# Cross attention on 8 cores: first loads issued in turn, first keys by 250 columns, low splits on VectorE

### What is the reference?

```python
Q = (hidden_states @ Wq.T + bq).reshape(B, L, NH, HD)      # B=32, L=56, NH=32, HD=16
K = (vision_features @ Wk.T + bk).reshape(B, Vn, NH, HD)   # Vn=1500, H=512
Vv = (vision_features @ Wv.T + bv).reshape(B, Vn, NH, HD)
scores = jnp.einsum('blhd,bvhd->bhlv', Q, K) / np.sqrt(HD).astype(np.float32)
mask = (attention_mask != 0)[:, None, None, :]
scores = jnp.where(mask, scores, -jnp.inf)
attn = jax.nn.softmax(scores, axis=-1)
ctx = jnp.einsum('bhlv,bvhd->blhd', attn, Vv).reshape(B, L, H)
attn_out = ctx @ Wo.T + bo
x = hidden_states + attn_out
mu = jnp.mean(x, axis=-1, keepdims=True)
var = jnp.mean(jnp.square(x - mu), axis=-1, keepdims=True)
return (x - mu) / jnp.sqrt(var + 1e-05) * ln_g + ln_b
```

### Which lines change?

The first loads wait for one another: each is issued when the one two places ahead has landed, and the loads of wv (first half) and of the constants come ahead of piece 3. The first step's keys are projected piece by piece, 250 columns at a time, in the order k0 k1 k2 v0 k3 v1 k4 k5 q v2. All six first low splits are on VectorE. The mask is staged in another part of `v_sb`, in 6 strips of 250. The orders on ScalarE and VectorE follow.

```diff
--- before.py
+++ after.py
@@ -115,7 +115,7 @@
         at += KT * D
         wv_raw = stage[:, at:at + KT * D].rearrange("p (h k n) -> p h k n", h=2, k=KT)
         v_flat = v_sb[:, :, :].rearrange("p c n -> p (c n)")
-        mask_bias = v_flat[0:B, 3 * D:3 * D + S]
+        mask_bias = v_sb[0:B, 0:6, DH:DH + S // 6]
         mask_i = mask_bias.bitcast(I32)
         c_stage = v_flat[:, 6 * D:6 * D + NR * KT * SP_].rearrange("p (r k n) -> p r k n", r=NR, k=KT)
         q_raw = att
@@ -204,8 +204,10 @@
 
         LAST = T - 1
 
-
-        LO_V = (0, 1, 3, 5)
+        def low_split(b, i):
+            if b == 0:
+                return c_lo_ready_v, i + 1
+            return c_lo_ready, (b - 1) * NP + i + 1
 
 
         def piece(b, i):
@@ -215,13 +217,6 @@
             if b == 0:
                 return (stage_loaded[i - NR], 16) if i >= NR else (raw_loaded[i], 16)
             return raw_loaded[i % NR], (2 * b + i // NR) * 16
-
-        def low_split(b, i):
-            if b == 0:
-                if i in LO_V:
-                    return c_lo_ready_v, LO_V.index(i) + 1
-                return c_lo_ready, (2, 4).index(i) + 1
-            return c_lo_ready, 2 + (b - 1) * NP + i + 1
 
 
         def parts(t):
@@ -277,21 +272,30 @@
             load_piece(0, 1)
             sp.wait_ge(wk_loaded[0], 16)
             load_piece(0, 2)
+            sp.wait_ge(*piece_loaded(0, 0))
+            sp.dma_start(wv_raw[:, 0], wvT[:, 0]).then_inc(wv_loaded[0], 16)
+            sp.wait_ge(*piece_loaded(0, 1))
+            sp.dma_start(const_sb[:, :], constants).then_inc(consts_loaded, 16)
             load_piece(0, 3)
-            sp.dma_start(const_sb[:, :], constants).then_inc(consts_loaded, 16)
-            sp.dma_start(wv_raw[:, 0], wvT[:, 0]).then_inc(wv_loaded[0], 16)
+            sp.wait_ge(*piece_loaded(0, 2))
             load_piece(0, 4)
+            sp.wait_ge(wv_loaded[0], 16)
             load_piece(0, 5)
-            sp.dma_start(mask_i, maskT).then_inc(mask_loaded, 16)
+            sp.dma_start(mask_i, maskT.rearrange("b (c n) -> b c n", c=6)).then_inc(mask_loaded, 16)
+            sp.wait_ge(*piece_loaded(0, 3))
             sp.dma_start(x_raw, xT).then_inc(x_loaded, 16)
+            sp.wait_ge(*piece_loaded(0, 4))
             sp.dma_start(wq_raw, wqT.rearrange("p (k n) -> p k n", k=KT)).then_inc(wq_loaded, 16)
+            sp.wait_ge(*piece_loaded(0, 5))
             sp.dma_start(wk_raw[:, 1:NG], wkT[:, 1:NG]).then_inc(wk_loaded[1], 16)
             sp.dma_start(wv_raw[:, 1], wvT[:, 1]).then_inc(wv_loaded[1], 16)
             sp.wait_ge(mask_ready, 1)
             sp.wait_ge(rows_set, 1)
-            sp.dma_start(kk[100:100 + B, 0].bitcast(F32), mask_bias).then_inc(mask_loaded, 16)
+            sp.dma_start(kk[100:100 + B, 0].bitcast(F32).rearrange("b (c n) -> b c n", c=6),
+                         mask_bias).then_inc(mask_loaded, 16)
             for j in range(NJ):
-                sp.dma_start(kk[KR:KR + 1, j].bitcast(F32), mask_bias[0:1]).then_inc(mask_row_loaded[j], 16)
+                sp.dma_start(kk[KR:KR + 1, j].bitcast(F32).rearrange("b (c n) -> b c n", c=6),
+                             mask_bias[0:1]).then_inc(mask_row_loaded[j], 16)
             sp.wait_ge(mask_loaded, 32)
             for j in range(NJ):
                 load_keys(0, j)
@@ -482,29 +486,32 @@
                 if g == NG - 1:
                     mm.then_inc(out_done, 1)
 
-            def project_first_k(q):
-
-                for i in (2 * q, 2 * q + 1):
-                    pe.wait_ge(c_hi_ready, i + 1)
+            def project_first_k(i):
+
+                q, half = divmod(i, 2)
+                pe.wait_ge(c_hi_ready, i + 1)
                 pe.wait_ge(wk_lo_ready, 1)
-                if bank_taken(0, "k", q):
+                if half == 0 and bank_taken(0, "k", q):
                     pe.wait_ge(*bank_taken(0, "k", q))
-                bank = part_bank(0, "k", q)[:, 0:SQ]
-                keys = slice(q * SQ, (q + 1) * SQ)
+                bank = part_bank(0, "k", q)[:, half * SP_:(half + 1) * SP_]
+                keys = slice(i * SP_, (i + 1) * SP_)
                 for k in range(KT):
                     nc.tensor.matmul(bank, wk_hi[:, 0, k], c_hi[:, k, keys], start=(k == 0), stop=False)
                     nc.tensor.matmul(bank, wk_lo[:, 0, k], c_hi[:, k, keys], start=False, stop=False)
-                for i in (2 * q, 2 * q + 1):
-                    pe.wait_ge(*low_split(0, i))
+                pe.wait_ge(*low_split(0, i))
                 for k in range(KT):
                     mm = nc.tensor.matmul(bank, wk_hi[:, 0, k], c_lo[:, k, keys], start=False, stop=(k == KT - 1))
-                mm.then_inc(kproj_done, 1)
+                if half:
+                    mm.then_inc(kproj_done, 1)
 
             project_first_k(0)
             project_first_k(1)
+            project_first_k(2)
             project_v(0, 0, 8)
-            project_first_k(2)
+            project_first_k(3)
             project_v(0, 8, 16)
+            project_first_k(4)
+            project_first_k(5)
             project_q()
             project_v(0, 16, 24)
 
@@ -690,14 +697,13 @@
                 act.wait_ge(vproj_done, t * NV + n + 1)
                 if t >= NG and g % 2 == 0 and n == 0:
                     act.wait_ge(pv_done, t - 2)
-                if t == 0 and n == 1:
-
+                if t == 1 and n == 0:
+
+                    act.wait_ge(c_lo_ready_v, NP)
+                if t == 2 and n == 0:
                     act.wait_ge(mask_loaded, 32)
                     for j in range(NJ):
                         act.wait_ge(mask_row_loaded[j], 16)
-                if t == 1 and n == 0:
-                    act.wait_ge(c_lo_ready, 2)
-                    act.wait_ge(c_lo_ready_v, len(LO_V))
                 c = (g % 2) * 2 * NV + 2 * n
                 half = slice((g // 2) * DH, (g // 2 + 1) * DH)
                 nc.scalar.copy(v_sb[0:SC, c:c + 2, half], part_bank(t, "v", n)[0:SC, :].rearrange(
@@ -733,17 +739,17 @@
             split_hi(0, 0)
             split_hi(0, 1)
             split_hi(0, 2)
-            split_hi(0, 3)
+            split_wv_hi(0)
             act.wait_ge(consts_loaded, 16)
             evict_k_hi(0, 0)
-            split_wv_hi(0)
+            split_hi(0, 3)
             split_hi(0, 4)
-            evict_k_hi(0, 1)
             split_hi(0, 5)
             evict_v(0, 0)
+            evict_k_hi(0, 1)
+            evict_v(0, 1)
+            split_wk_hi(1)
             evict_k_hi(0, 2)
-            split_wk_hi(1)
-            evict_v(0, 1)
             for g in range(NG):
                 act.wait_ge(q_raw_ready, g + 1)
                 nc.scalar.copy(q_nat[:, 0, g], q_raw[:, g].rearrange("p (b l) -> p b l", b=B)).then_inc(q_hi_ready, 1)
@@ -913,14 +919,16 @@
             split_wk_lo(0)
             split_lo(0)
             split_lo(1)
-            split_lo(3)
-            dve.wait_ge(consts_loaded, 16)
-            evict_k_lo(0, 0)
+            split_lo(2)
             dve.wait_ge(wv_hi_ready, 1)
             nc.vector.tensor_tensor(wv_lo[:, 0], wv_raw[:, 0], wv_hi[:, 0].bitcast(F32),
                                     ALU.subtract).then_inc(wv_lo_ready, 1)
+            dve.wait_ge(consts_loaded, 16)
+            evict_k_lo(0, 0)
+            split_lo(3)
+            split_lo(4)
+            split_lo(5)
             evict_k_lo(0, 1)
-            split_lo(5)
             dve.wait_ge(mask_loaded, 16)
             nc.vector.tensor_scalar(mask_bias, mask_i, 0, MASKED, ALU.is_equal, ALU.mult).then_inc(mask_ready, 1)
             nc.vector.tensor_copy(ident_r[:, :], ident[:, 0:PW]).then_inc(ident_ready, 1)
@@ -1039,8 +1047,6 @@
             nc.gpsimd.memset(qt[KR:KR + 3, :, :, :, :].bitcast(F32), 1.0)
             nc.gpsimd.memset(kk[KR:KR + 3, :, :].bitcast(F32), -1.0).then_inc(rows_set, 1)
             pool.wait_ge(rows_set, 1)
-            split_lo(0, 2)
-            split_lo(0, 4)
             pool.wait_ge(consts_loaded, 16)
             query_blocks(0)
             pool.wait_ge(wv_hi_ready, 2)
```

### What did one profiled run look like?

One profiled execution on the slowest core, in us unless ns is written; L12 is line 12 of the kernel. 1 busy time (PEld: TensorE's weight loads), 2 busy tenths in 40 slices (PEclk: granted clock), 3 DMA queues, 4 the chain that ended last, 5 costly groups with the idle time before them and its releaser, 6 DMA issues.

```text
span 497.4 us, 10536 instructions; the slowest of 8 cores (489.4 to 497.4 us)
## 1 busy us (share of the span) xinstructions
PE 470.6 (95%) x4468; PEld 417.5 (84%) x4468; DVE 368.8 (74%) x405; ACT 204.4 (41%) x396; POOL 78.1 (16%) x54
## 2 busy tenths in 40 slices
PE   1999999999999999999899999999899999999992
PEld 1798889898898989898798989989698998988770
DVE  2554877797778777797677778787766978788675
ACT  3554434454443333455333443355333333443340
POOL 4303000145000000053100000044200000100412
PEclk9999999999999999999999999999899999999996
DMA  7975624548066523549057441749138470717201
GB/s 235 307 162 157 140 48 86 119 127 196 1 142 171 127 61 71 129 116 199 15 112 203 85 103 32 168 101 192 38 70 196 110 165 2 163 24 156 53 1 37
DMA packets 20478, 57.44 MB, mean 115 GB/s; under 512 B 9352, under 2 KB 9480, under 8 KB 20176
## 3 DMA queue, kind: packets, MB, share of 16 engines
q1 hardware_dynamic: 20432, 56.78, 48.9%
HBM read 18.28 MB, written 0.46 MB: 38 GB/s over the span
## 4 chain that ended last, share of the span: by engine, by line
PE 84%; DMA 7%; DVE 5%; issue 1%; SPq 1%; ACT 1%; ACTq 0%; DVEq 0%
PE ps_keys L420 15%; PE ps_rows L400 8%; PE ps_o L437 8%; PE ps_v L380 6%; PE ps_v L381 5%; PE ps_v L382 5%; PE ps_k L356 5%; PE ps_k L358 5%; PE ps_k L357 5%; DMA kk_sb<-k_hi_sb 4%; PE ps_k L380 3%; PE ps_k L381 3%; PE ps_k L382 3%; PE ps_v L356 2%; DVE m_raw_sb L866 2%; PE ps_v L358 2%
## 5 line engine op out<-in xcount | busy, mean ns | idle before, releaser
L866 DVE TENSOR_REDUCE m_raw_sb<-ps_rows 112x1 f32<-112x1500 f32 x64 | 110.1, 1720 | 85.4 <-PE ps_rows L400 85.4
L878 DVE TENSOR_REDUCE p_sum_sb<-p_ring_sb 125x112 f32<-125x1344 f32 x61 | 156.0, 2557 | 0.0
L719 ACT ACTIVATE p_ring_sb<-ps_keys 125x448 f32<-125x448 f32 x192 | 97.6, 545 | 78.2 <-PE ps_keys L420 78.1
L420 PEld LDWEIGHTS ps_keys<-qt_sb,kk_sb 99*125 99x125 f32 x768 | 98.7, 188 | 14.2 <-ACT p_ring_sb L719 7.9
L420 PE MATMUL ps_keys<-qt_sb,kk_sb 99*125 99x112 f32 x768 | 101.0, 267 | 4.7 <-ACT p_ring_sb L719 4.7
L380 PE MATMUL ps_v<-wv_hi_sb,c_hi_sb 128*125 128x256 f32 x248 | 73.4, 296 | 0.0
L381 PE MATMUL ps_v<-wv_lo_sb,c_hi_sb 128*125 128x256 f32 x248 | 69.8, 282 | 0.0
L382 PE MATMUL ps_v<-wv_hi_sb,c_lo_sb 128*125 128x256 f32 x248 | 69.7, 281 | 0.0
L1034 POOL TENSOR_TENSOR qt_sb<-q_sb,const_sb 96x448 fp32r<-96x448 f32 x16 | 14.9, 931 | 295.8 <-PE ps_keys L420 279.4
L709 ACT CAST qt_sb<-ps_rows 3x112 fp32r<-3x112 f32 x64 | 15.3, 240 | 98.5 <-PE ps_rows L406 98.4
L400 PE MATMUL ps_rows<-kk_sb,qt_sb 97*112 97x500 f32 x192 | 55.6, 397 | 0.0
(11 more groups left out here) (104 smaller groups left out, 632.0 us busy)
## 6 DMA issues: line engine op xcount, KB each, us to landing
kk_sb<-k_hi_sb SPq DMA_DIRECT2D x128, 187.5 KB, 3.4
kk_sb<-k_lo_sb SPq DMA_DIRECT2D x64, 187.5 KB, 3.3
raw_sb<-ctxT SPq DMA_DIRECT2D x21, 500.0 KB, 6.4
v_sb_sb<-ctxT SPq DMA_DIRECT2D x3, 500.0 KB, 10.7
p_ring_sb<-wvT SPq DMA_DIRECT2D x2, 512.0 KB, 13.2
p_ring_sb<-wqT SPq DMA_DIRECT2D x1, 1024.0 KB, 14.9
wo_out_sb<-woT SPq DMA_DIRECT2D x1, 1024.0 KB, 6.2
q_sb<-q_nat_sb SPq DMA_DIRECT2D x36, 28.0 KB, 2.1
```

What stands on the lines that cost most here:

```text
L420: mm = nc.tensor.matmul(ps_keys[n % 2][0:SC, c * PW:(c + 1) * PW], kk[0:KR + 3, j, at:at + SC], q, start=True, stop=True)
L719: nc.scalar.activation(p_ring[0:SC, u % NPR, i * SH:(i + 1) * SH], ps_keys[n % 2][0:SC, 0:SH * PW].rearrange("p (c n) -> p c n", c=SH), AC ...
L866: nc.vector.tensor_reduce(m, ps_rows[0:PW, :, 0:SQ], AX.XY, ALU.max).then_inc(raw_max_ready, 1)
L878: nc.vector.tensor_reduce(p_sum[0:SC, t % 2, j], p_ring[0:SC, u % NPR].rearrange("p c n -> p n c"), AX.X, ALU.add).then_inc(sum_ready, 1)
```

### What were the times without the change?

| | |
|---|---|
| median of 3 runs | 496.16 us (495.65 to 496.38) |
| the profiled execution's own time | 499.21 us |
| its span, slowest core (all cores 489.4 to 497.4) | 497.4 us |
| TensorE matmul busy | 470.6 us (95%) |
| VectorE busy | 368.8 us (74%) |
| ScalarE busy | 204.4 us (41%) |
| GpSimd busy | 78.1 us (16%) |
| mean granted TensorE clock of the slowest core | 0.987 |

### What happened to the run time?

New time over old: 1.0093, so slower.

The changed kernel takes 502.07 us (median of 5, 499.93 to 508.99) against 496.16 us (495.31 to 497.74) of the kernel before. The ratio is 1.0093, 95% interval 1.0057 to 1.0129: slower by 0.9%, where 0.4% faster was forecast. The ratios, and the medians over cores in the table further down, leave out executions over 1.5% above the fastest: here the two of 508.30 us (the profiled one) and 508.99 us, in which single cores are slow and no die as a whole. The profile is therefore read core by core, and by medians over its cores.

What follows compares the result with a forecast made beforehand. The prediction took TensorE to bound the kernel, so only its prologue idle time was open to gain: 1.1 + 0.8 + 0.8 - 0.5 = 2.2 us off 496.16 gives 494.0 us, range 491.8 to 496.0 us.

Steps and rivals of the forecast that it cites:

- The first product 1.9 us sooner: Prologue, TensorE's first idle time: one cast fewer (1.1 us) and piece 0 landing sooner (0.8 us) together take off 1.9 us.
- only one cast to wait for: Before the first product: with keys by 250 columns it needs only one cast, so starts about 1.1 us sooner.
- Piece 0 lands 0.8 us sooner: First loads: pacing takes constants, wv and pieces 3 to 5 out of the way, an estimated 0.8 us.
- Whatever is gained there should carry through to the end: From prologue to kernel end: time gained where TensorE stands idle in the prologue should shorten the whole kernel.
- The later loads of wq and wk have slack, because TensorE comes to them after 27 us: Prologue loads: wq and wk may land later, since TensorE needs them only after 27 us; no cost counted.
- The way to the slower side: First step: waits idle DMA, wk lands 3 to 4 us later, last key eviction held; about 498 us, slower chance 0.06.
- The short stalls between 14 and 19 us: TensorE in the prologue: these stalls, the largest 0.5 us at the first V product, should mostly go, gaining 0.8 us.
- All low splits on VectorE come in time: First step: with GpSimd running no split, VectorE's six splits should take some 7 us and come in time.
- the cost of twice as many matmuls of 250 columns: First step's key matmuls on TensorE: twice as many of half the columns should cost 0.5 us.

### Why was the prediction wrong?

**The main cause.** The changed kernel's time is set, in its first 45 us, by a chain beside TensorE: last key part of step one evicted, 12 key loads of some 13 us through one pair of buffers, second step's first key eviction. TensorE meets this chain in the second step. The change made the chain end 2.9 us later (that eviction starts at 43.9 us in the median of the cores, 41.0 us before), so TensorE stood for 2.1 to 3.4 us there, and on four of the eight cores its clock then fell to 0.50 to 0.79 over five us. With buffers of their own for the second step's keys, and everything else as changed, that stall and that drop were gone, the ratio to the kernel before went from 1.0093 (1.0057 to 1.0129) to 1.0014 (0.9945 to 1.0082), and the median core from 496.9 to 491.8 us, the kernel before's. The two intervals overlap; the medians over cores and the traces are what carries this.

**The first product 1.9 us sooner: right in the sum, by other parts.** It stood at 8.2 us in the median of the cores, against 10.1 us. But the term "only one cast to wait for", put at 1.1 us, gave 1.6 us: from the first cast to the first product it now takes 1.1 us instead of 2.7 us, since on most cores ScalarE had also waited for piece 1. "Piece 0 lands 0.8 us sooner", for which no row was given, gave some 0.3 us (first cast at 7.1 us instead of 7.4 us). That the two errors cancel is luck.

**"Whatever is gained there should carry through to the end": the step that failed.** The prediction took it that TensorE alone bounds the kernel, so that only its own idle time counts. Two things took the gain. First the chain above: with the first product held back by 3.6 us in the changed kernel the time did not grow (501.71 us, ratio 1.0083, against 502.07 us and 1.0093), because the chain of evictions and key loads ends at its own time. Second the stalls of the first 30 us: with the chain's hold removed, the head start of 1.9 us was there and still the median core was not faster than before. The sign was in the trace of before: there too TensorE had to wait 1.15 us at this same bank on one core of eight (core 5):

```profile
44.27 0.50 PE L356 MATMUL ps_k<-c_hi_sb,wk_hi_sb 128*128 128x500 f32 x1 [1.15 <-DVE k_lo_sb L858]
```

**"The later loads of wq and wk have slack, because TensorE comes to them after 27 us": failed.** ScalarE comes to wk before TensorE does, and the change had put that cast ahead of the last key eviction. ScalarE waited 3.37 us for wk on core 1, while the product it should evict had been ready since 27.4 us. With these two swapped the kernel took 498.72 us, ratio 1.0049. With the order of parts of before as well, 498.01 us, ratio 1.0035; what is left then is of the size that the paced loads alone cost in the kernel before (ratio 1.0047).

**The way to the slower side was the one that came.** The prediction had named late wk in front of the last key eviction, at about 498 us, and gave slower a chance of 0.06. It left out the single pair of key buffers and the clock, and the kernel took 502.07 us. Behind the 3.41 us stall of core 1 the granted clock was 0.50, and products of 500 columns followed each other after 0.42 us instead of 0.23 us. The Trainium skill, "TensorE: Matmul & The Clock Gate", section "HAM oscillation — how this bites in real kernels", describes just this: a wait for data throttles the array, and the next work starts at the low clock. The trace agrees on core 1; cores 2 and 6 kept 1.00 after stalls of 3.2 us.

**The short stalls between 14 and 19 us "should mostly go", 0.8 us: failed.** They grew: between the first product and 30 us TensorE stood 1.4 us in the median of the cores, against 0.4 us before. The first V product, whose wait had been 0.5 us on the slowest core, waited 2.10 us on core 1, because TensorE came sooner to a bank whose eviction now stood behind the cast of wv on ScalarE and behind wv's low part on VectorE. Pacing adds to it: with the paced loads put into the kernel before and nothing else, piece 3 was cast late, TensorE stood 2.63 us on core 3, and the ratio was 1.0047 (1.0014 to 1.0080). The paced loads clear the way for the first pieces and delay those behind.

**All low splits on VectorE come in time: right.** Each took 1.20 us, against 2.05 us while GpSimd split beside it. The Trainium skill, "GPSIMD Engine Reference", section "Specifications", has the two engines share their ways into on-chip memory, with contention where VectorE reads two inputs; the trace agrees in direction, with these two numbers.

**Not measured alone:** the cost of twice as many matmuls of 250 columns, put at 0.5 us. The trace gives an estimate: 12 products of 250 columns take their turn in 1.41 us and 12 of 500 columns in 2.72 us (core 1 of the changed kernel, from 24.48 to 25.89 us and from 36.16 to 38.88 us), so three thirds cost some 3 x (2 x 1.41 - 2.72) = 0.3 us. Open is why the small mask load takes up to 7 us, which kept the key loads from starting at 25 us when the parts were in the old order. The parts of the loss don't add up to the whole by ratio: undoing the pacing alone left 1.0079, since the changed order then waits for wv instead.

### What carries over to other kernels?

Before counting an earlier start as gain, follow each chain beside the busy engine to the first place where it must meet it: single buffers, evictions, on-chip copies. In an engine's fixed program, a cast that waits for a load belongs behind every eviction that is ready sooner (here the swap took the ratio from 1.0093 to 1.0049). A test by delay is cheap: hold the supposed bottleneck's start back, and if the time stays, its start was not the limit. The test says this of the kernel it is made in: here another limit appeared once the first was gone.

### What did the runs show beyond that?

Stalls of much the same length differ in what they cost: of the changed kernel's cores, 1, 3 and 7 (3.28 to 3.41 us) had a clock of 0.50 to 0.58 over five us and more, while 2 and 6 (3.19 and 3.25 us) had none of it. Shorter stalls can be followed by a drop too: with the last key eviction ahead of the cast of wk, 1.99 and 2.03 us on cores 6 and 1 were followed by 0.50, and 2.39 us on core 5 by none. Since the slowest of eight cores counts, it is enough that some core is hit. Over the executions that count for the ratio, 11 of 24 cores of the changed kernel had a mean clock under 0.988, against 15 of 224 cores in 28 executions of the kernel before.
